# Key stage of a two-layer cross-attention kernel: context turned by DMA and joined on GpSimd instead of TensorE transposes, weight cast as multiply and add

**Profiler page.** How to read it: one execution, slowest core, us unless ns; L and a number is a source line. 1 busy time by engine, 2 the same in 40 slices (tenths; PEclk the granted TensorE clock), 3 DMA queues, 4 the chain that set the end, 5 groups by cost and what they waited for, 6 DMA issues and landing times. The chain is left out here.

```text
span 747.3 us, 17878 instructions
## 1 busy us (share of the span) xinstructions
PE 684.4 (92%) x6709; PEld 351.9 (47%) x6736; DVE 590.8 (79%) x958; ACT 491.4 (66%) x885; POOL 394.2 (53%) x343
## 2 busy tenths in 40 slices
PE   7899999999977777699999988999999999987997
PEld 3454455454545555544444434444444444433643
DVE  6878788988744677769999869799899899886455
ACT  4878867676724666566767727787787887874440
POOL 2000009999953666432212318878878888753224
PEclk9999999999998999999999999999999999999999
DMA  6234646466324232004433320000000000015606
GB/s 172 81 115 158 200 171 169 122 157 156 101 66 136 67 81 71 22 17 72 80 74 59 73 39 1 1 2 1 1 1 1 1 2 1 1 36 76 116 1 225
DMA packets 92600, 54.72 MB, mean 73 GB/s; under 512 B 76964, under 2 KB 76964, under 8 KB 92516
## 3 DMA queue, kind: packets, MB, share of 16 engines
q1 hardware_dynamic: 91764, 53.06, 28.3%
q10 hardware_dynamic: 752, 0.52, 0.4%
HBM read 32.00 MB, written 4.19 MB: 48 GB/s over the span
## 5 line engine op out<-in xcount | busy, mean ns | idle before, releaser
L1452 POOL TENSOR_TENSOR query_qn<-query_eq,query_rq 128x1024 f32<-128x1024 f32 x64 | 122.0, 1906 | 33.1 <-DVE query_rq L1383 31.4
L695 ACT ACTIVATE keys_ek<-keys_psK,keys_mk 128x512 f32<-128x512 f32 x128 | 86.9, 684 | 37.6 <-DVE keys_mk L545 35.7
L545 DVE TENSOR_REDUCE keys_mk<-keys_psK 128x2 f32<-128x1024 f32 x64 | 77.8, 1218 | 16.7 <-PE keys_psK L754 16.5
L1374 DVE TENSOR_REDUCE query_mq<-query_psQ 128x16 bf16<-128x1024 f32 x64 | 75.4, 1178 | 15.5 <-PE query_psQ L1540 15.5
L1380 DVE TENSOR_REDUCE query_lq<-query_eq 128x16 f32<-128x1024 f32 x64 | 77.3, 1207 | 2.1 <-ACT query_eq L1471 1.8
L1471 ACT ACTIVATE query_eq<-query_psQ 128x1024 f32<-128x1024 f32 x64 | 65.6, 1026 | 13.4 <-PE query_psQ L1552 13.4
L1561 PE MATMUL query_psX<-all_ident,query_qn 128*128 128x128 f32 x512 | 69.9, 279 | 0.4 <-ACT query_qT L1478 0.4
L765 PE MATMUL keys_psT<-all_ident,keys_ek 128*128 128x128 f32 x512 | 69.9, 280 | 0.0
L777 PE MATMUL keys_psG<-keys_eT,keys_cT 128*64 128x512 f32 x256 | 69.0, 617 | 1.0 <-issue 0.9
L765 PEld LDWEIGHTS keys_psT<-all_ident,keys_ek 128*128 128x128 f32 x512 | 54.8, 141 | 27.8 <-issue 20.0
L1478 ACT ACTIVATE query_qT<-query_psX 128x1024 f32<-128x1024 f32 x64 | 65.9, 1029 | 0.3 <-PE query_psX L1561 0.2
(11 more groups left out here) (284 smaller groups left out, 1474.7 us busy)
## 6 DMA issues: line engine op xcount, KB each, us to landing
all_ring<-in_L_ffn_w_down_dram SPq DMA_DIRECT2D x8, 688.0 KB, 4.7
all_ring<-in_L_ffn_w_gate_dram SPq DMA_DIRECT2D x10, 512.0 KB, 4.9
all_ring<-in_L_ffn_w_up_dram SPq DMA_DIRECT2D x10, 512.0 KB, 4.0
all_x_res<-in_x_dram SPq DMA_DIRECT2D x4, 1024.0 KB, 6.6
att_ctx_n<-in_ctx_dram SPq DMA_DIRECT2D x16, 256.0 KB, 2.9
out_dram<-all_x_res SPq DMA_DIRECT2D x16, 256.0 KB, 2.4
all_cf<-in_ctx_dram SPq DMA_DIRECT2D x15, 256.0 KB, 2.7
att_w_nat<-in_L_ffn_W_dram SPq DMA_DIRECT2D x4, 256.0 KB, 3.9
```

The costliest lines, as they stand in the source:

```text
L545: dve.tensor_reduce(mk[:, c, :], psK[c % 2][:, :, :], X, ALU.max, negate=True).then_inc(mk_ok, 1)
L695: act.activation(ek[t % 2][b][:, c, :], psK[c % 2][:, b, :], ACT.Exp, bias=mk[:, c, b:b + 1], accum_out=le[t % 2][:, b, c:c + 1]).then_inc ...
L1374: dve.tensor_reduce(mq[g % 2][:, :, 0:HEADS], psQ[g % 2][:, :, :].rearrange("p b (h d) -> p b h d", d=D), X, ALU.max, negate=True).then_in ...
L1452: pool.tensor_tensor(qn[m % 2][:, :, :], eq[m % 3][:, :, :], rq[m % 2][:, :].unsqueeze(2).broadcast_to([P, 2 * HEADS, D]), ALU.mult).then_ ...
```

**Timings so far.**

| | before |
|---|---|
| time, median of 3 runs (lowest to highest) | 745.33 us (744.64 to 747.0) |
| profiled execution, its own time | 749.21 us |
| its span | 747.3 us |
| busy in the span: TensorE, VectorE, ScalarE, GpSimd | 684.4, 590.8, 491.4, 394.2 us |
| mean granted TensorE clock | 0.991 |
| GpSimd addition, 128x1024 f32 (L1452), mean | 1906 ns |
| GpSimd cast of weights to bf16 (L510), mean of all forms | 3796 ns |
| transposing DMA of 128x1024 f16 in the last stage, issue to landing | 3.2 us |

**Computes.**

```python
x  = x + L0_xattn(layernorm(x), ctx)                # 8 heads over 512 positions, 64 channels
x  = x + L0_ffn(layernorm(x))                       # weights rounded to -1, 0, 1 times their mean magnitude
x  = x + L1_xattn(layernorm(x), ctx)
x  = x + L1_ffn(layernorm(x))

def L1_xattn(q, ctx):                               # q, ctx: (32, 64, 512)
    qh = softmax(Wq q, over the 64 channels of a head) * 64 ** -0.5
    kh = softmax(Wk ctx, over the 512 positions)    # (32, 8, 64, 512)
    vh = Wv ctx
    context = einsum('bhdn,bhen->bhde', kh, vh)
    out = Wo einsum('bhde,bhdn->bhen', context, qh) + bo
    return out / max(norm(out), 1e-12) * g * 8

def bitlinear(x, w, scale):                         # in L0_ffn; w: (1376, 512), (1376, 512), (512, 1376)
    w_mean = mean(abs(w))
    w_q = clip(round(w / (w_mean + 1e-5)), -1, 1)
    return einsum('...i,oi->...o', x, w_q * w_mean * scale)
```

**Patch.** For each tile one DMA turns both 16-bit parts of the context, 128 rows by 1024 elements, into `csT`; GpSimd adds the turned high and low parts into `cT`. TensorE's four transposes of the f32 context and ScalarE's copy of them are gone, and the waits that belonged to them (on `c_ps`, and those of the PSUM bank shared with the matrix of each batch) are replaced by waits on the new DMA's semaphore. The join of tile t + 1 stands on GpSimd behind the casts of tile t. The cast of the weights, which added -ROUND and then 0, multiplies by 1 and adds -ROUND.

```diff
@@ -350,8 +350,9 @@
     with ExitStack() as ctx:
         s = Scope(nc, ctx, "keys")
         cf, c_in = k.cf, k.ctx_in
-        cs_hi = [s.sb(f"cs_hi{p}", [P, L], F16) for p in range(2)]
-        cs_lo = [s.sb(f"cs_lo{p}", [P, L], F16) for p in range(2)]
+        cs = [s.sb(f"cs{p}", [P, 2, L], F16) for p in range(2)]
+        cs_hi, cs_lo = ([b[:, n, :] for b in cs] for n in range(2))
+        csT = s.sb("csT", [P, 2, NC, P], F16)
         cT = [s.sb(f"cT{p}", [P, NC, P]) for p in range(2)]
         mk = s.sb("mk", [P, NC, 2])
         ek = [[s.sb(f"ek{p}{b}", [P, NC, L]) for b in range(2)] for p in range(2)]
@@ -367,9 +368,9 @@
         psT = [s.ps(f"psT{b}", [P, 512]) for b in range(2)]
         psG = s.ps("psG", [P, 512])
         psM = s.ps("psM", [P, 512])
-        (hi_ok, lo_ok, c_ps, cT_ok, k_ps, mk_ok, ek_ok, t_ps, eT_act, eT_dve, g_ps, gT_ok, m_ps, rl_ok,
+        (hi_ok, lo_ok, csT_in, cT_ok, k_ps, mk_ok, ek_ok, t_ps, eT_act, eT_dve, g_ps, gT_ok, m_ps, rl_ok,
          M_ok) = (s.sem(n) for n in (
-             "hi_ok lo_ok c_ps cT_ok k_ps mk_ok ek_ok t_ps eT_act eT_dve g_ps gT_ok m_ps rl_ok M_ok").split())
+             "hi_ok lo_ok csT_in cT_ok k_ps mk_ok ek_ok t_ps eT_act eT_dve g_ps gT_ok m_ps rl_ok M_ok").split())
         wa_act, wa_dve, sum_ok, sum_ps, inv_ok, pad_ok, round_ok, clip_ok, cast_ok, st_ok, mv_ok = (s.sem(n) for n in (
             "wa_act wa_dve sum_ok sum_ps inv_ok pad_ok round_ok clip_ok cast_ok st_ok mv_ok").split())
         turn_in = [s.sem(f"turn_in{p}") for p in range(2)]
@@ -422,8 +423,13 @@
 
             def context(t):
                 sp.wait_ge(lo_ok, t - 1)
-                sp.wait_ge(c_ps, t - 1)
                 sp.dma_start(cf[t % 2][:, :], nat[t]).then_inc(c_in[t % 2], 16)
+
+            def turn_context(t):
+                sp.wait_ge(lo_ok, t + 1)
+                wait(sp, cT_ok, t)
+                sp.dma_start_transpose(csT[:, :, :, :].rearrange("p a c n -> p (a c) n"),
+                                       cs[t % 2][:, :, :].rearrange("p a b -> p (a b)")).then_inc(csT_in, 16)
 
             def summed(u):
                 if u % 3 == 2:
@@ -465,9 +471,12 @@
             for u in range(RING):
                 load_unit(sp, a, k, u)
             context(2)
+            turn_context(0)
             for t in range(TILES):
                 if t + 3 < TILES:
                     context(t + 3)
+                if t + 1 < TILES:
+                    turn_context(t + 1)
                 if t == 2:
                     for h in range(2):
                         sp.dma_start(k.bv2[HALF[h], :], a["bv0"].unsqueeze(1)).then_inc(two_in, 16)
@@ -495,7 +504,13 @@
             def high(t):
                 pool.wait_ge(c_in[t % 2], 16 * (t // 2) + 16)
                 wait(pool, k_ps, NC * (t - 1))
-                pool.tensor_scalar(cs_hi[t % 2][:, :], cf[t % 2][:, :], 1.0, 0.0, ALU.mult, ALU.add).then_inc(hi_ok, 1)
+                wait(pool, csT_in, 16 * (t - 1))
+                pool.tensor_scalar(cs_hi[t % 2], cf[t % 2][:, :], 1.0, 0.0, ALU.mult, ALU.add).then_inc(hi_ok, 1)
+
+            def joined(t):
+                pool.wait_ge(csT_in, 16 * (t + 1))
+                wait(pool, g_ps, NC * (t - 1))
+                pool.tensor_tensor(cT[t % 2][:, :, :], csT[:, 0, :, :], csT[:, 1, :, :], ALU.add).then_inc(cT_ok, 1)
 
             def ternary(v):
                 n, blocks, src = unit_of(a, v)
@@ -507,7 +522,7 @@
                 pool.tensor_scalar(r, r, ROUND + 1.0, ROUND - 1.0, ALU.min, ALU.max).then_inc(clip_ok, 1)
                 pool.wait_ge(clip_ok, v + 1)
                 wait(pool, turn_in[v % 2], turned_by(v - 2))
-                pool.tensor_scalar(st[v % 2][:, 0:w], r, -ROUND, 0.0, ALU.add, ALU.add).then_inc(cast_ok, 1)
+                pool.tensor_scalar(st[v % 2][:, 0:w], r, 1.0, -ROUND, ALU.mult, ALU.add).then_inc(cast_ok, 1)
 
             pool.memset(k.ident[:, :], 0.0).then_inc(zero_ok, 1)
             pool.memset(k.ind[:, :], 0.0).then_inc(zero_ok, 1)
@@ -523,6 +538,7 @@
             high(1)
             for p in range(2):
                 pool.memset(st[p][:, FF:FFC * P], 0.0).then_inc(pad_ok, 1)
+            joined(0)
             for t in range(TILES):
                 if t + 2 < TILES:
                     high(t + 2)
@@ -531,13 +547,16 @@
                         pool.wait_ge(inv_ok, 3)
                         pool.wait_ge(pad_ok, 2)
                     ternary(v)
+                if t + 1 < TILES:
+                    joined(t + 1)
 
         @block.vector
         def _(dve):
             def low(t):
                 dve.wait_ge(hi_ok, t + 1)
                 wait(dve, k_ps, NC * (t - 1))
-                dve.tensor_tensor(cs_lo[t % 2][:, :], cf[t % 2][:, :], cs_hi[t % 2][:, :], ALU.subtract).then_inc(lo_ok, 1)
+                wait(dve, csT_in, 16 * (t - 1))
+                dve.tensor_tensor(cs_lo[t % 2], cf[t % 2][:, :], cs_hi[t % 2], ALU.subtract).then_inc(lo_ok, 1)
 
             def keys_max(t, c):
                 dve.wait_ge(k_ps, NC * t + c + 1)
@@ -682,11 +701,6 @@
 
         @block.scalar
         def _(act):
-            def transposed(t):
-                act.wait_ge(c_ps, t + 1)
-                wait(act, g_ps, NC * (t - 1))
-                act.activation(cT[t % 2][:, :, :].rearrange("p a b -> p (a b)"), psM[:, :], ACT.Copy).then_inc(cT_ok, 1)
-
             def exponentials(t, c):
                 act.wait_ge(mk_ok, NC * t + c + 1)
                 wait(act, t_ps, 2 * NC * (t - 1))
@@ -713,8 +727,6 @@
             act.wait_ge(const_ok, CONSTS)
             for c in range(NC + 1):
                 exponentials(c // NC, c % NC)
-                if c == 2:
-                    transposed(0)
             for t in range(TILES + 1):
                 for c in range(NC):
                     if t < TILES and c < NC - 1:
@@ -727,8 +739,6 @@
                         act.wait_ge(g_ps, NC * t)
                         wait(act, m_ps, t - 1)
                         act.activation(gT[:, :], psG[:, :], ACT.Copy).then_inc(gT_ok, 1)
-                    if c == 1 and t + 1 < TILES:
-                        transposed(t + 1)
                     if c >= 2 and c - 2 < len(sums_at(t)):
                         magnitudes(sums_at(t)[c - 2])
                     if c == 1 and t == TILES - 1:
@@ -736,14 +746,6 @@
 
         @block.tensor
         def _(pe):
-            def context(t):
-
-                pe.wait_ge(lo_ok, t + 1)
-                wait(pe, M_ok, t - 2)
-                for c in range(NC):
-                    mm = pe.transpose(chunk(psM, c), chunk(cf[t % 2], c), k.ident[:, :])
-                mm.then_inc(c_ps, 1)
-
             def keys(t, c):
 
                 pe.wait_ge(lo_ok, t + 1)
@@ -780,8 +782,9 @@
 
             def matrix(t):
                 pe.wait_ge(gT_ok, t + 1)
-                pe.wait_ge(cT_ok, min(t + 3, TILES))
                 wait(pe, M_ok, t)
+                if t == CAST - 1:
+                    pe.wait_ge(inv_ok, 1)
                 for n in range(HEADS):
                     mm = pe.matmul(chunk(psM, n // 2)[HALF[n % 2], :], gT[:, n * D:(n + 1) * D], k.wv_wo[:, n, :],
                                    start=True, stop=True)
@@ -828,7 +831,6 @@
             pe.wait_ge(w_ok, WK_OK)
             keys(0, 0)
             keys(0, 1)
-            context(0)
             turned_two()
             turned_queries()
             keys(0, 2)
@@ -848,10 +850,6 @@
                         gather(t, c - 1)
                     if c == 0 and t > 0:
                         gather(t - 1, NC - 1)
-                    if c == 1 and t + 1 < TILES:
-                        if t == CAST:
-                            pe.wait_ge(inv_ok, 1)
-                        context(t + 1)
                     if c == 2 and t > 0:
                         matrix(t - 1)
                     if c == 3 and t == CAST - 1:
```

**After the run.** The kernel now needs 1.7% less time.

The changed kernel took 734.1 us (median; 732.97 to 734.57) against 745.81 us for the kernel before on the same chip: 11.7 us less, ratio 0.983 with a 95% interval of 0.9809 to 0.9851.

What follows compares the result with a forecast made beforehand. The prediction took TensorE to set the pace of the key stage, working without a gap. From 745.3 us it took 8.9 us for the transposes and added back 0.8 us for waits on VectorE: about 737 us, range 733 to 743.

Steps and rivals of the forecast that it cites:

- The main cause: Key stage: TensorE sets the pace, 12.61 us a tile without a gap; the change takes four context transposes out.
- The price of a transpose: TensorE's steady loop: the four transposes hold it 0.59 us a tile, 15 sets counted, 8.9 us; the first set counts nothing.
- The cast makes room for the join: GpSimd, 24.3 of 25 us busy: cast falls from 4.85 towards 1.43 us, making room for a join of about 1 us.
- The prediction's other reason for the fast cast: Key stage's end: GpSimd's last cast, ending at 213.66 us, gets out of the way; otherwise only part of 8.9 us shows.
- The loss to VectorE: Key stage's tiles: VectorE's uneven slots may give TensorE small waits, 0.5 to 1 us off the gain, 0.8 in the sum.
- The way to slower: Nine casting tiles: late transfer and join delay each first gather some 4.2 us, 38 us in all, 774 us; slower 0.08.

**Why the prediction was right, and which of its steps were off.**

**The main cause.** TensorE set the pace of the key stage, and the change took four transposes per tile out of its stream. A tile fell from 12.61 to 12.02 us and the stage ended 9.03 us earlier (221.27 to 212.24 us). In a second pair of traces the stage ended 9.6 us earlier (221.04 to 211.40). With the four transposes alone put back on TensorE, a tile took 12.60 us, the stage ended at 220.42 us and the kernel took 744.29 us, 0.9982 (0.9955 to 1.0009) of the time before. With the turns of all but two tiles left out of the kernel before, no DMA turn in their place and the fast cast, the stage ended at 213.09 us, so the DMA turn and the join cost the stage nothing that shows.

**The price of a transpose: right.** The prediction took 0.59 us per tile from the distance between the start of the transposes and the start of what follows, 15 times, 8.9 us; the stage gave 9.03 and 9.6 in two pairs of traces. It did not take the mean duration of one (286 ns, four of them 1.14 us), since the instructions overlap: 0.59 us after the first of the four the next work starts. The Trainium skill, "TensorE: Matmul & The Clock Gate", Part 4 on the PE-mode transpose, has about 275 ns for one 128x128 bf16 transpose in a kernel's context. The mean duration here, of f32, is near it, but what TensorE gained per transpose is 0.59 / 4 = 0.15 us.

**The cast makes room for the join: right.** The prediction said that GpSimd, busy for 24.3 of 25 us, could not take the join without the faster cast. The cast of 128x1376 fell from 4.85 to 1.34 us, GpSimd to 15.95 of 25 us, and the join was done 12.4 us before its first reader. With the turn by DMA but the old cast, gathers on TensorE waited up to 4.7 us for a join, 10.0 us in all, the stage ended at 227.76 us and the kernel took 748.85 us, 1.0038 (1.0017 to 1.0059) of the time before. The prediction's other reason for the fast cast, that a slow last cast would stand in the way of the stage's end, is not what this run shows: its last cast ended at 218.79 us, 9.0 us before the stage's end. With the cast alone the time was 0.9999 (0.997 to 1.0028) of it, although GpSimd lost 43 us of work: it was a neighbour of the bound, not the bound.

**The loss to VectorE: wrong.** The prediction took 0.8 us off for small waits on VectorE. None came in the loop over the tiles: the tile shrank by the full 0.59 us, TensorE stayed busy for 25 of 25 us while VectorE stood at 22.13, and the waits of the loop hold none of TensorE's matrix work for VectorE. The term of 0.8 us was 0 there.

**The way to slower: not met, and half of its mechanism seen.** The prediction feared 774 us, from a transfer behind the weights' transfers and a join behind the casts that together come some 4.2 us late on each of nine casting tiles. The transfer did take longer than the 3.2 us assumed, 5.5 us to landing, and the join 1.2 us rather than 1.0; but in the casting tile that was read both start more than a tile ahead of the first gather that uses them (146.82 and 155.15 us, against 168.72). Only the slow cast made the join late, in five waits of 10.0 us in all and not 38. The Trainium skill, "GPSIMD Engine Reference", section 4.1 on engine selection, has GpSimd about two times slower than VectorE on two-input operations and roughly at line rate on one input. By its two inputs the trace agrees, nearly: the join of 128x512 took 1.15 us in the loop, VectorE's subtraction of two inputs of that size 0.68 us. By one input it agrees, roughly, for the multiply-and-add cast alone (1.34 us for 1376 columns, where VectorE's maximum over 1024 columns took 1.20 us): as two additions the same one-input operation took 4.85 us instead of 1.34, and there the measurement decides.

**What the sum did not have.** The timed gain was 11.7 us and not 8.3, and the part beyond the key stage's 9.0 us lies in stages that the change does not touch. With the stage's 9.0 us alone the time would have been about 736.8 us (745.81 - 9.03, an estimate), so the forecast did not need the other 2.7 us, and nothing in the prediction foresaw them. The next stage took 101.3 and 97.6 us in two traces of the kernel before, 97.4 and 94.0 us in two of the changed kernel (the first of each pair some 0.3 us long, as the record of the product that ends it is missing), 99.5 us with the cast alone, 97.3 us with the turns left out and nothing in their place, 96.5 us with TensorE's turns put back, and 95.0 us with the DMA turn and the old cast. It moves with the granted clock (0.93 and 0.98 in the two traces of before), but 97.6 and 94.0 us came at the same 0.98, so the clock alone is not its cause. Grouped afterwards, the four traces with the DMA turn have 94.0 to 97.4 us and the four without it 97.3 to 101.3; at the granted clock of 0.98 it is 94.0 and 95.0 against 97.3 and 97.6. That points at the DMA turn, but by what way it would act on a later stage is not shown. The last stage, from its first product to the span's end, took 67.4 to 67.6 us in the four traces with 60 or 64 context transposes in TensorE's stream and 66.0 to 66.6 us in the four with none or 8. In its timeline a product waits for a DMA that turns the normalised x (`all_tl_x_n`), first before and then after the change:

```profile
691.22 0.47 PE L1891 MATMUL tail_psR<-all_ring,all_tl_x_T 128*128 128x40 f16 x12 [1.49 <-DMA all_tl_x_T<-all_tl_x_n]
```

```profile
676.92 0.47 PE L1889 MATMUL tail_psR<-all_ring,all_tl_x_T 128*128 128x40 f16 x12 [0.22 <-DMA all_tl_x_T<-all_tl_x_n]
```

Counted from the stage's first product, this one starts 11.4 to 11.7 us later in the four traces with 60 or 64 transposes and 10.1 to 10.2 us later in the other four. One thing goes with it in all eight: the queue that the profile calls instruction (q8) has a packet 7.5 to 8.5 us after that first product in those with 60 or 64, and 0.5 to 1.5 and again 12.5 to 13.5 us after it in the other four. TensorE's stream of instructions got shorter, and this may have moved that packet; no run tried it. These 1 to 1.5 us belong with the change by the traces; the cause is open.

**What to carry to other kernels.**

Where one engine runs without a gap, price what is taken off it by the distance between the starts of its neighbours in the timeline, not by the mean duration of the instructions: here 0.59 us and not 1.14 us per tile, 8.9 us in all, and the stage gave 9.0 and 9.6 us. Before giving work to another engine, look at how full that engine is in that stretch and how far ahead its product can run; a second change that earns nothing alone (the cast, 0.9999) can be what decides whether the first one pays (748.85 or 734.1 us). What lies behind the changed stage can move by several us from one trace to the next, so read the gain at the stage's end and not off the span.

**What the runs showed that was not expected.**

GpSimd's tensor-scalar operation depends strongly on how the same arithmetic is written: the cast of 128x1376 f32 to bf16 took 4.85 us as two additions and 1.34 us as multiply by 1 and add. The share of the 16 DMA engines' time that the packets of the kernel's main queue took in the first 212 us rose from 49.2% to 67.8% with 16 turns of 256 KB, the loads of the context went from 2.7 to 5.1 us to landing, and yet in the loop over the tiles TensorE's matrix work waited for none of them.
